# Turning the context's bf16 halves by DMA instead of float32 transposes on TensorE, with two pairs in the loop's body

### Which function is being tuned?

```python
q = rmsnorm((layernorm(x) @ Wq).reshape(B, Sq, 16, 128), gq)
k = rmsnorm((ctx @ Wk).reshape(B, 361, 16, 128), gk)
v = (ctx @ Wv).reshape(B, 361, 16, 128)
attn = softmax(einsum('bqhd,bkhd->bhqk', q, k) / sqrt(128))
x = x + tanh(g_xattn) * (einsum('bhqk,bkhd->bqhd', attn, v).reshape(B, Sq, 2048) @ Wo)
x = x + tanh(g_ffn) * bitlinear_ffn(layernorm(x))
```

### What was edited?

The float32 transposes of the context on TensorE and the two evictions behind each of their banks go away, for the first pair as well. GpSimd's split writes both halves side by side in one tile, and SyncE turns them by DMA transposes, 6 a pair, ahead of the key transposes of turns 5 and 6. The split halves are kept for two pairs at a time, so the split of the next pair moves from turns 7 and 8 to turns 1 to 4, and the raw context has one buffer instead of two. Since the buffer alternates by pair, the body of the hardware loop holds two pairs: it runs 7 times instead of 15, and two pairs follow unrolled. The sequence of uses of the shared banks loses the four context entries.

```diff
+    BODY = 2
+    LOOPS = (PAIRS - 1) // BODY
...
-            order += [("ctx", b, c) for b in range(2) for c in range(CC)] + [("x", 0), ("x", 1)]
+            order += [("x", 0), ("x", 1)]
...
+        ctx_early = khat[:, :, :].rearrange("p a n -> p (a n)")[:, 0:KVT * DC].rearrange("p (t d) -> p t d", t=KVT)
         ksplit = sb("ksplit", [P, KVT, 2, G * D], BF16)
         kT = sb("kT", [P, 2, 2, G, SKF], BF16)
-        ctx_raw = sb("ctx_raw", [P, 2, KVT, DC], F32)
-        nat_hi, nat_lo = sb("nat_hi", [P, 2, KVT, DC], BF16), sb("nat_lo", [P, 2, KVT, DC], BF16)
-        ctxT_hi, ctxT_lo = sb("ctxT_hi", [P, 2, CC, SKP], BF16), sb("ctxT_lo", [P, 2, CC, SKP], BF16)
+        ctx_raw = sb("ctx_raw", [P, KVT, DC], F32)
+        nat = sb("nat", [P, 2, 2, KVT, 2, DC], BF16)
+        ctxT = sb("ctxT", [P, 2, 2, CC, SKF], BF16)
...
+            def turn_ctx(j, b, par):
+
+                for t in range(KVT):
+                    rows = -(-KV[t] // 16) * 16
+                    sp.wait_ge(nat_ready, (j * 2 + b) * KVT + t + 1)
+                    sp.sem_inc(sp_passed, 1)
+                    sp.dma_start_transpose(ctxT[:, b, :, :, t * P:t * P + rows].rearrange("p a c s -> p (a c) s"),
+                                           nat[0:rows, par, b, t, :, :].rearrange("s a d -> s (a d)")
+                                           ).then_inc(ctxT_in[b], 16)
...
+            load_ctx(0, 0, ctx_raw), load_ctx(0, 1, ctx_early)
             for b in range(2):
-                load_ctx(0, b)
                 load_x(0, b, xin, x_in)
             for n, (src, hi, lo) in enumerate(pieces):
+                if n == STAGES:
+                    sp.wait_ge(nat_zero, 1)
+                    turn_ctx(0, 0, 0), turn_ctx(0, 1, 0)
...
-            def turn(i, u, last):
+            def turn(i, u, last, par):
                 if not last and u == 1:
+                    sp.wait_ge(nat_ready, (i * 2 + 2) * KVT)
+                    load_ctx(i + 1, 0, ctx_raw)
                     for b in range(2):
-                        sp.wait_ge(ctxT_hi_done, (i * 2 + b + 1) * CC)
-                        sp.sem_inc(sp_passed, 1)
-                        sp.wait_ge(nat_ready, (i * 2 + b + 1) * KVT)
-                        sp.sem_inc(sp_passed, 1)
-                        load_ctx(i + 1, b)
                         sp.wait_ge(xT_hi_done, i * 2 + b + 1)
                         load_x(i + 1, b, xin, x_in)
+                if not last and u == 3:
+                    sp.wait_ge(nat_ready, (i * 2 + 3) * KVT)
+                    load_ctx(i + 1, 1, ctx_raw)
+                if not last and u in (UNITS - 3, UNITS - 2):
+                    sp.wait_ge(keys_done, tile(i, u + 1, KVT - 1) + 1)
+                    sp.sem_inc(sp_passed, 1)
+                    turn_ctx(i + 1, u - (UNITS - 3), 1 - par)
...
-            with sp.Fori(0, PAIRS - 1) as i:
+            with sp.Fori(0, LOOPS) as j:
+                for r in range(BODY):
+                    for u in range(1, UNITS + 1):
+                        turn(j * BODY + r, u, False, r)
+            for i in range(LOOPS * BODY, PAIRS):
                 for u in range(1, UNITS + 1):
-                    turn(i, u, False)
-            for u in range(1, UNITS + 1):
-                turn(PAIRS - 1, u, True)
+                    turn(i, u, i == PAIRS - 1, i % BODY)
...
-                    first = isinstance(i, int) and i < 0
-                    eng.wait_ge(shared_free, use(i if first or u >= UNITS else i - 1, ("ctx", b, CC - 1))[0] + 1)
+                    eng.wait_ge(ctxT_in[b], (i + u // UNITS + 1) * (KVT * 16))
...
-            def turn_ctx(i, b, c):
-                ps = shared_bank(i, ("ctx", b, c))
-                if c == 0:
-                    eng.wait_ge(ctx_in[b], (i + 2) * 32)
-                for t in range(KVT):
-                    last = pe.transpose(ps[:, t * P:t * P + KV[t]],
-                                        ctx_raw[0:KV[t], b, t, c * P:(c + 1) * P], ident[0:KV[t], 0:KV[t]])
                 last.then_inc(shared_done, 1)
...
-            def turn_ctx_hi(i, b, c):
-                n, k = use(i, ("ctx", b, c))
-                eng.wait_ge(shared_done, n + 1)
-                copy(ctxT_hi[:, b, c, 0:SK], shared_ps[k][:, 0:SK]).then_inc(ctxT_hi_done, 1)
...
-            def turn_ctx_lo(i, b, c):
-                n, k = use(i, ("ctx", b, c))
-                eng.wait_ge(ctxT_hi_done, ((i + 1) * 2 + b) * CC + c + 1)
-                low(ctxT_lo[:, b, c, 0:SK], shared_ps[k][:, 0:SK],
-                    ctxT_hi[:, b, c, 0:SK]).then_inc(shared_free, 1)
...
-            def split_ctx(i, b, t):
-
+            def split_ctx(j, b, t, par, raw):
+
+                n = (j * 2 + b) * KVT + t
                 if t == 0:
-                    eng.wait_ge(ctx_in[b], (i + 2) * 32)
+                    eng.wait_ge(ctx_in[b], (j + 1) * 32)
                     eng.sem_inc(pool_passed, 1)
-                    if not (isinstance(i, int) and i < 0):
-
-                        eng.wait_ge(shared_done, use(i, ("m", UNITS - 2 + b, CC - 1))[0] + 1)
+                    if not (isinstance(j, int) and j == 0):
+
+                        eng.wait_ge(shared_done, use(j - 1, ("m", 1, CC - 1))[0] + 1)
                         eng.sem_inc(pool_passed, 1)
-                raw = ctx_raw[0:KV[t], b, t, :]
-                pool.tensor_copy(nat_hi[0:KV[t], b, t, :], raw).then_inc(nat_hi_done, 1)
-                eng.wait_ge(nat_hi_done, ((i + 1) * 2 + b) * KVT + t + 1)
-                pool.tensor_tensor(nat_lo[0:KV[t], b, t, :], raw, nat_hi[0:KV[t], b, t, :],
-                                          ALU.subtract).then_inc(nat_ready, 1)
+                pool.tensor_copy(nat[0:KV[t], par, b, t, 0, :], raw[0:KV[t], t, :]).then_inc(nat_hi_done, 1)
+                eng.wait_ge(nat_hi_done, n + 1)
+                pool.tensor_tensor(nat[0:KV[t], par, b, t, 1, :], raw[0:KV[t], t, :], nat[0:KV[t], par, b, t, 0, :],
+                                   ALU.subtract).then_inc(nat_ready, 1)
...
-                new_ctx = v == UNITS and not last
-                if new_ctx:
-                    split_ctx(i, 0, 0), split_ctx(i, 0, 1)
+                new_ctx, b = u in (1, 3) and not last, u // 2
...
                 if new_ctx:
-                    split_ctx(i, 0, 2)
+                    split_ctx(i + 1, b, 0, 1 - par, ctx_raw)
...
+            for b, raw in enumerate((ctx_raw, ctx_early)):
+                for t in range(KVT):
+                    split_ctx(0, b, t, 0, raw)
             deviation(-1, 0), deviation(-1, 1)
-            for b in range(2):
-                for t in range(KVT):
-                    split_ctx(-1, b, t)
```

More of the change, by code:

```diff
@@ L70, in shared_uses @@
                 order += [("q", u, 0)]
-            if u == UNITS - 3 and not last:
-                order += [("ctx", 0, 0)]
             if more_queries(u, last):
                 order += [("q", u, 1)]
-            if u == UNITS - 3 and not last:
-                order += [("ctx", 0, 1)]
             order += [("m", u, 0), ("m", u, 1)]
@@ L84, in shared_uses @@
                 order += [("x", 1)]
-            if u == UNITS - 3 and not last:
-                order += [("ctx", 1, 0), ("ctx", 1, 1)]
             if has_mixed(v, last):
@@ L199, in attention_block @@
         x1_out = [sem(f"x1_out{b}") for b in range(2)]
-        nat_hi_done, nat_ready = sem("nat_hi_done"), sem("nat_ready")
+        nat_hi_done, nat_ready, nat_zero = sem("nat_hi_done"), sem("nat_ready"), sem("nat_zero")
+        ctxT_in = [sem(f"ctxT_in{b}") for b in range(2)]
         ln_st_done, ln_mv_done = sem("ln_st_done"), sem("ln_mv_done")
@@ L211, in attention_block @@
         shared_done, shared_free = sem("shared_done"), sem("shared_free")
-        ctxT_hi_done, xT_hi_done, u_hi_done = sem("ctxT_hi_done"), sem("xT_hi_done"), sem("u_hi_done")
+        xT_hi_done, u_hi_done = sem("xT_hi_done"), sem("u_hi_done")
         q_hi_done, q_sq_done, o_hi_done = sem("q_hi_done"), sem("q_sq_done"), sem("o_hi_done")
@@ L243, in _, with load_ctx @@
             sp.dma_start(g_row[:, 2:3], g_xattn.partition_broadcast(P)).then_inc(small_in, 16)
-            def load_ctx(j, b):
+            def load_ctx(j, b, raw):
                 row = (j * 2 + b) * SK
                 full = (KVT - 1) * P
-                sp.dma_start(ctx_raw[:, b, 0:KVT - 1, :],
+                sp.dma_start(raw[:, 0:KVT - 1, :],
                              ctx_rows[bass.ds(row, full), :].rearrange("(t p) d -> p t d", p=P)
                              ).then_inc(ctx_in[b], 16)
-                sp.dma_start(ctx_raw[0:KV[-1], b, KVT - 1, :],
+                sp.dma_start(raw[0:KV[-1], KVT - 1, :],
                              ctx_rows[bass.ds(row + full, KV[-1]), :]).then_inc(ctx_in[b], 16)
+            def turn_ctx(j, b, par):
[6 more added lines that the diff above has]
+                                           ).then_inc(ctxT_in[b], 16)
             def load_x(j, b, dst, s):
@@ L349, in keys @@
                 for c in range(CC):
```

(76 more changed lines are left out.)

### Where does the old version spend its time?

The page is one execution under the profiler, slowest core; times in us unless marked ns, Lnnn a source line. Parts: engine busy times, 40 slices in busy tenths (PEclk is TensorE's granted clock), DMA queues, the critical chain, the costliest instruction groups (busy, mean ns, idle before and its releaser), DMA issues. The chain is left out here.

```text
span 2560.4 us, 53642 instructions
## 1 busy us (share of the span) xinstructions
PE 2306.1 (90%) x16826; PEld 1620.0 (63%) x16826; DVE 1924.2 (75%) x4239; ACT 1602.3 (63%) x3290; POOL 1218.5 (48%) x1537
## 2 busy tenths in 40 slices
PE   3699999999999999999999999999999997399998
PEld 2477767676767677776767676767676775244443
DVE  4577777787777777777777777777777775569996
ACT  3566767676766666666666666666666674654443
POOL 4356565555555656555555555555555552000000
PEclk8799999999999999999999999999999999699999
DMA  5455555555555564545465646464646453524443
GB/s 182 114 97 109 105 104 108 100 113 98 116 92 122 89 116 91 120 91 117 92 122 91 122 88 123 86 123 90 125 86 123 88 111 71 218 55 118 107 118 96
DMA packets 837287, 277.40 MB, mean 108 GB/s; under 512 B 797584, under 2 KB 809136, under 8 KB 836528
## 3 DMA queue, kind: packets, MB, share of 16 engines
q1 hardware_dynamic: 837040, 274.08, 52.1%
HBM read 63.21 MB, written 13.11 MB: 30 GB/s over the span
## 5 line engine op out<-in xcount | busy, mean ns | idle before, releaser
L1023 POOL TENSOR_TENSOR ksplit<-khat,ksplit 128x512 bf16<-128x512 f32 (+1 forms) x384 | 449.8, 1173 | 103.4 <-ACT ksplit L551 103.3
L763 DVE TENSOR_TENSOR khat<-keys_ps,krs 128x512 f32<-128x512 f32 (+1 forms) x384 | 263.5, 686 | 284.4 <-POOL krs L1017 284.4
L1014 POOL TENSOR_SCALAR kvar<-kss 128x4 f32<-128x4 f32 (+1 forms) x384 | 84.7, 220 | 680.4 <-DVE kss L753 680.4
L1017 POOL TENSOR_TENSOR krs<-kvar,minus_half 128x4 f32<-128x4 f32 (+1 forms) x384 | 387.1, 1008 | 32.0
L556 ACT ACTIVATE ksq<-keys_ps 128x512 f32<-128x512 f32 (+1 forms) x384 | 228.8, 597 | 254.6 <-PE keys_ps L25 254.6
L571 ACT ACTIVATE early<-score_ps,nbias,qrs 100x361 f32<-100x361 f32 x512 | 330.5, 651 | 89.7 <-DVE nbias L781 87.2
L23 PE MATMUL keys_ps<-wk_hi,ctxT_hi 128*128 128x512 bf16 (+1 forms) x768 | 301.9, 393 | 67.9 <-issue 36.2
L580 ACT ACTIVATE psplit<-early,rden 100x361 bf16<-100x361 f32 x512 | 304.6, 595 | 59.9 <-DVE rden L787 58.9
L793 DVE SCALAR_TENSOR_TENSOR psplit<-early,rden,psplit 100x361 bf16<-100x361 f32 x512 | 311.6, 619 | 5.7 <-ACT psplit L580 3.7
L771 DVE TENSOR_REDUCE nmax<-score_ps 100x1 f32<-100x361 f32 x512 | 269.3, 526 | 55.9 <-PE score_ps L25 55.6
L753 DVE TENSOR_REDUCE kss<-ksq 128x4 f32<-128x512 f32 (+1 forms) x384 | 260.1, 677 | 54.6 <-ACT ksq L556 43.1
(11 more groups left out here) (156 smaller groups left out, 5421.2 us busy)
## 6 DMA issues: line engine op xcount, KB each, us to landing
ctx_raw<-in_ctx SPq DMA_DIRECT2D x32, 256.0 KB, 3.1
xin<-in_x SPq DMA_DIRECT2D x32, 200.0 KB
xres<-in_x SPq DMA_DIRECT2D x32, 200.0 KB
x_rows<-xres SPq DMA_DIRECT2D x32, 200.0 KB
xin<-x_rows SPq DMA_DIRECT2D x25, 256.0 KB, 2.9
xres<-x_rows SPq DMA_DIRECT2D x25, 256.0 KB, 2.6
out<-xres SPq DMA_DIRECT2D x25, 256.0 KB, 2.7
kT<-ksplit SPq DMA_TRANSPOSE x384, 3.1
```

The lines of the kernel that those rows point to most:

```text
L763: dve.tensor_tensor(khat[0:KV[t], k, :].rearrange("p (h d) -> p h d", h=G), keys_ps[k][0:KV[t], :].rearrange("p (h d) -> p h d", h=G), rs, ...
L1017: pool.tensor_tensor(krs[0:KV[t], k, :], kvar[0:KV[t], k, :], minus_half[0:KV[t], 0:G], ALU.pow).then_inc(krs_done, 1)
L1023: pool.tensor_tensor(ksplit[0:KV[t], t, 1, :], khat[0:KV[t], (u + t) % 2, :], ksplit[0:KV[t], t, 0, :], ALU.subtract).then_inc(k_lo_done, 1)
```

### What were the times without the change?

| what | value |
|---|---|
| median of the timed runs | 2559.78 us (2559.45 to 2561.59) |
| profiled execution, its own time | 2562.17 us |
| its span | 2560.4 us |
| PE busy | 2306.1 us, 90% |
| DVE busy | 1924.2 us, 75% |
| ACT busy | 1602.3 us, 63% |
| POOL busy | 1218.5 us, 48% |
| mean granted TensorE clock | 0.966 of full |
| DMA transposes in the attention | kT x384, 3.1 us to landing; pT x256, 3.4 us |

### What was predicted before the run?

TensorE was taken to set the pace in the attention loop. Transposes 20, qT_lo waits 33, oT_lo waits 12.3 and edges 33 us sum to 98, less 10 for returning waits: 2472 us, 8 in 10 between 2450 and 2500.

### What happened to the run time?

New time over old: 0.9686, so faster.

| what | before | after |
|---|---|---|
| median of the timed runs | 2559.61 us | 2480.66 us (2475.19 to 2482.65) |
| ratio | | 0.9686 (95%: 0.9672 to 0.9701) |
| span of the profiled execution | 2560.4 us | 2480.5 us |
| PE busy | 2306.1 us, 90% | 2256.4 us, 91% |
| DVE busy | 1924.2 us, 75% | 1903.3 us, 77% |

A forecast was written before the change was run, and what follows sets the result against it.

The forecast's parts named there:

- The main cause: Attention loop: context transposes leave TensorE, about 20 us; waits for qT_lo, 33 us, and for oT_lo, 12.3 us, go too.
- waits on shared PSUM banks: Attention loop: 30 waits for qT_lo in turn 5, 33.1 us, and waits for oT_lo before turn 6's transposes, 12.3 us, go.
- the forecast 20: TensorE in the loop: four groups of three transposes in each of 15 pairs, 0.37 us a group, at most 22 us.
- The start of the kernel: Before the loop: should come out even, with the split moved ahead and the context's transposes off TensorE.
- The DMA transposes: SyncE's queue: six added a pair, half as wide as a key transpose; the key transposes behind them have room.
- The feared rival: SyncE's queue: context DMA transposes delay key and probability transposes; TensorE waits 8 us a pair, near 2582 us; slower 0.03.
- The loop's edge: Hardware loop: 2.6 us idle plus halved clock behind it, 4.1 us an edge; six edges instead of 14 save 33 us.
- 10 us for waits that return: Attention loop: 10 us taken off for waits returning in part as others, since VectorE stays near three quarters busy.

### Why was the prediction right, and where its sum was off?

**The main cause, as forecast.** The kernel got 79 us faster chiefly because the float32 transposes of the context and their evictions left TensorE's path: the kernel before with only these left out of the loop fell by 68 us, from 2562.5 to 2494.0 us. The forecast for this part was 65 us: 20 for the transposes on TensorE and 45 for the waits on shared PSUM banks that they caused. With the transposes kept but given no bank entry and no eviction of their own, the kernel took 2509.2 us, 12 to 15 us more than with none; read from the starts of the matmuls, the transposes held TensorE for 20 us. So they are worth 12 to 20 us and the waits and evictions 48 to 56. The runs do not show the forecast 20 to be wrong; the waits were put a little low. The larger part of the price of these operations lay not in the operations but in their places in a two-bank rotation: a query or mixing product had to wait until VectorE had read a bank out.

**The start of the kernel, as forecast.** It was to come out even. The query squares of the first pair start at 132.59 us of the span after the change and at 132.64 us before.

**The DMA transposes, as forecast.** The sum had put them at nothing. That they would hide behind other work was right: with them left out of the changed kernel's loop it took 2483.6 us, against 2480.7 with them. The feared rival, key transposes held up behind them on SyncE's queue, did not occur.

**The loop's edge, sized a little too high.** An edge is where the hardware loop jumps back to the start of its body. The forecast gave 33 us for eight edges, 4.1 us each, of which 1.5 us for a halved clock seen behind one edge. The stretch of a pair that holds the edge is 34.6 us with it and 31.1 without in the kernel before, 33.6 and 30.4 in the kernel after: 3.2 to 3.5 us an edge, 26 to 28 us for eight. The idle of 2.6 us was right; the 1.5 us for the clock were too much. The row from which they came is the common case in the kernel before: behind 10 of its 14 edges the 12 key matmuls take 3.8 to 4.3 us instead of 2.6, at a granted clock of 0.60 to 0.67. But a pair behind such an edge is only 0.8 us longer than one behind an edge at full clock (34.8 against 34.1 us from turn 7 to turn 1), so about half of what the key matmuls lose is made good within the pair. In the changed kernel none of the six edges has the halved clock.

**What that step did not see.** It took the edge's price to be free for the taking. The two-pair body alone made the kernel only 8 us faster, and added to the kernel without transposes it gave 1 us (2494.0 to 2493.1). SyncE issues loads and key transposes from one queue, in order. In the kernel with the two-pair body and without transposes it comes late with the key transposes: ScalarE waits 32.5 us in total for them, and the stretch from turn 1 to turn 3 grows from 30.5 to 32.7 us. Two things go into this. Where a pair begins behind no edge, TensorE no longer pauses while SyncE works off its loads, and the stretch is 32.4 us. Where a pair begins behind an edge, SyncE now stands 3.9 to 4.2 us itself, and the stretch is 33.6 us. The changed kernel shows neither: SyncE stands 0.7 us at an edge, has four loads ahead of the key transposes instead of six, and ScalarE's wait is absent. That fits the change's move of one context load to turn 3, but no run moved this load alone, and none gave the changed kernel its 14 edges back.

Why SyncE stands so long in the two kernels that join the two-pair body to the old order of loads and splits was not settled. Its next instruction follows the branch by 3.0 to 3.8 us there and by 0.25 to 0.34 us in the other six kernels, three of which have a two-pair body as well. One of the two DMA queues marked as carrying instructions moved more packets, 145 and 144 against 88 before and 114 after, which points to code loading and shows no more. The Trainium skill, Runtime: NRT & Kernel Launch, section Instruction fetch mechanics, says that a taken branch to a page outside the sequencer's window stalls on a fetch; the idle of 2.2 to 2.8 us that TensorE shows at each edge would fit that, but no run here shows the fetch itself.

**The step that failed: 10 us for waits that return.** The allowance was for a busy VectorE in general, and GpSimd's splits were thought of only as a possible hold-up of the key scales. The main part of what came back was the splits' new place, and they cost time by another way. The changed kernel with its splits left out of the loop took 2459.4 us, about 21 us less, and the stretch from turn 1 to turn 3 fell from 32.1 us to the 30.5 us of the kernel before. With the splits in turns 1 to 4, TensorE waits in the loop 16.4 us for khat (the scaled keys) instead of 2.9, 9.6 for uT (the mixed context) instead of 5.5 and 9.3 for xT_lo (the rest half of the transposed input) instead of 6.5, all of them VectorE's results. The key scales are not what is held up: VectorE's own wait for them in the loop is 267.2 us with the splits and 267.0 without. The timeline of the changed kernel at the third split of a sequence, VectorE first and then GpSimd; nbias is the bias of a head's exponential, psplit its scaled probabilities, nat the split context:

```profile
1139.62 0.80 DVE L765 TENSOR_TENSOR nbias<-nmax,qrs 100x1 f32<-100x1 f32 x1
...
1141.46 1.72 DVE L777 SCALAR_TENSOR_TENSOR psplit<-early,rden,psplit 100x361 bf16<-100x361 f32 x2
```

```profile
1139.26 2.27 POOL L995 TENSOR_TENSOR ksplit<-khat,ksplit 128x512 bf16<-128x512 f32 x2
1141.47 0.40 POOL L1025 CAST nat<-ctx_raw 105x256 bf16<-105x256 f32 x1
1141.95 0.84 POOL L1027 TENSOR_TENSOR nat<-ctx_raw,nat 105x256 bf16<-105x256 f32 x1
1146.98 0.19 POOL L986 TENSOR_SCALAR kvar<-kss 128x4 f32<-128x4 f32 x1 [4.19 <-DVE kss L737]
```

The same two scalings of the kernel before, with no split beside them:

```profile
1054.98 1.09 DVE L793 SCALAR_TENSOR_TENSOR psplit<-early,rden,psplit 100x361 bf16<-100x361 f32 x2
```

Beside the split the pair takes 1.72 us and not 1.09. GpSimd is not what is late: its next key scale finds it idle for 4.19 us, waiting for VectorE. Over the whole execution the mean of this instruction was 619 ns before, 641 ns after and 588 ns without the splits.

The whole trace of the changed kernel says the same. In its loop 90 of these scalings overlap a split and take 895 ns in the mean; the 377 beside neither a split nor GpSimd's scaling of the keys take 585 ns. VectorE's reductions do not stretch: the maximum of the scores takes 526 ns beside a split and 529 alone, the sum of the squared keys 671 and 678. In the 15 stretches from turn 1 to turn 3 VectorE is busy 25 us more than without the splits (403 against 378), and the stretches are 24 us longer. Two instructions make up nearly all of it: the nbias products (50.3 against 38.3 us) and the scalings, 0.8 us more a pair. Both read two operands from SBUF.

The Trainium skill, SBUF — State Buffer, section SBUF: two separate sides, says that GpSimd and certain VectorE instructions, among them those with two SBUF inputs, take turns on a shared pair of ports, one blocked until the other's instruction ends. Which instructions stretched and which did not agrees with it. The records do not show which of the two waited for which, and no run kept the splits and took only the contact away.

In its old place the split does not seem to have been free either: the last stretch of a pair, where it stood, is 31.1 us in every kernel that has it there and 30.4 in those that have not, 11 us over 15 pairs. No run took the split out of that place alone, so these 11 us are inferred. The move thus cost 24 us in turns 1 to 3 and gave about 11 back.

**The sum.** Transposes and bank waits 68, edges 27, the moved splits minus 13: 82 us, against 79 measured and a forecast of 98 less 10. The time of 2480.7 us lies 9 us above the forecast of 2472 and inside its range. The edges were 6 us too large, the transposes and their waits together 3 too small, and the splits' net price of 13 us was left out. That the allowance of 10 us came close to these 13 was luck, since it stood for something else. Without it the forecast would have been 2462 us, 19 below the measured time.

### What carries over to other kernels?

Price an operation by what waits for its buffer, not only by its engine time: twelve short transposes a pair cost 12 to 20 us in all, and their places in a two-bank rotation 48 to 56. When work is moved between stretches of a pipeline, ask which neighbour engine it will now run beside: here GpSimd's split stretched VectorE's two-input instructions, though GpSimd was busy for only 48% of the span. A pause of the compute engines, such as a loop's edge, can also let the slowest queue catch up; before it is removed, look at how late that queue is.

### What did the runs show of the hardware?

- A loop's edge cost TensorE 2.2 to 2.8 us of idle before and after the change, and 3.2 to 3.5 us in all with what follows. The granted clock fell from 2.4 to 1.2 GHz behind 10 of 14 edges before and behind none of six after. The idle does not tell them apart: behind 2.81 us the 12 key matmuls took 2.60 us, behind 2.77 us they took 4.10.
- SyncE's pause at an edge, from the last issue ahead of it to the first behind it, was 0.7 to 1.0 us in six kernels and 3.7 to 4.4 us in two.
- Beside one 105x256 split on GpSimd (0.40 and 0.84 us) two 100x361 VectorE instructions took 1.72 us instead of 1.09; over the loop such an instruction took 895 ns beside a split and 585 ns beside neither a split nor GpSimd's scaling of the keys.
- Six DMA transposes a pair of up to 128x512 bf16, three issued in 4.04 us, added no measurable time beside 40 others a pair.
